# Gates behind the second expert layer, part of a rectified layer on VectorE, and a new channel order and place for the first attention projections

### What is the reference?

```python
def reference(x, txt, ...):
    h = _L0_tok_ref(x, ..., 4, 8)          # 4x4 patches of the image attend within the patch, 256 tokens of 64 channels
    h = concatenate([h, txt], axis=1)      # 384 tokens an image
    h = h + _L0_attn_ref(_layernorm(h), ...)   # differential attention, 16 heads of 16 channels
    h = h + _L0_ffn_ref(_layernorm(h), ...)    # shared MLP and 4 experts, the best 2 of them
    h = h + _L1_attn_ref(_layernorm(h), ...)
    h = h + _L1_ffn_ref(_layernorm(h), ...)
    return h

def _L1_ffn_ref(x, Wr, W1s, b1s, W2s, b2s, W1p, b1p, W2p, b2p):
    shared = gelu(x @ W1s + b1s) @ W2s + b2s
    rw = softmax(x @ Wr, axis=-1)
    topw, topi = top_k(rw, 2)
    topw = topw / sum(topw, axis=-1, keepdims=True)
    mask = sum(one_hot(topi, 8) * topw[..., None], axis=-2)
    h = gelu(einsum('bsd,edf->bsef', x, W1p) + b1p)
    priv = einsum('bsef,efd->bsed', h, W2p) + b2p
    routed = einsum('bsed,bse->bsd', priv, mask)
    return shared + routed
```

### Which lines change?

The column order of the query and key weights becomes channel by channel, eight heads at a time, and the DRAM scratch follows it: a load now takes eight heads of a channel in one piece. All eight projections of the first image go ahead of the last value loop, over seven banks instead of two; the first key projections of the patch stage come before the queries. In the token stage the second layer is no longer fed with gated tiles: each expert's two y tiles sum in a bank of their own (three banks in turn), VectorE multiplies that bank with the gate and adds it to a total, and the bias joins the transposes of the output. The slots go from three to two, the lag of y behind x from four tiles to two. The gates of both image pairs have buffers of their own and are loaded in four pieces a pair instead of eight. The choice of the two best experts is split into two steps that stand apart in the order. The first pair's second half of rectified first layers (f_l11:0) is made by VectorE instead of ScalarE.

```diff
-        sp.dma_start(scratch[:, t // 2, 8 * (t % 2):8 * (t % 2) + 8].rearrange("q m d n -> (m d) q n"), parts[:, t]).then_inc(in_dram[t // 2], 16)
+        sp.dma_start(scratch[:, t // 2, t % 2].rearrange("q p n -> p q n"), parts[:, t]).then_inc(in_dram[t // 2], 16)
 
     def load(side, groups):
 
         sp.wait_ge(in_dram[side], 32 * images_before + 32)
         for g in groups:
             part = (Q_PARTS, K_PARTS)[side][g]
-            sp.dma_start((qe, ke)[side][16 * g:16 * g + 16, :, :], scratch[part, side].rearrange("m d n -> d m n")).then_inc(done, 16)
+            sp.dma_start((qe, ke)[side][16 * g:16 * g + 16, :, :].rearrange("d (c m) n -> d c (m n)", c=2),
+                         scratch[part, side].rearrange("c (d m) n -> d c (m n)", m=8)).then_inc(done, 16)
...
-        front_ps = [(ahead_ps, stats_ps)[j % 2] for j in range(len(FRONT))]
+        front_ps = [ahead_ps, stats_ps, misc, bps[0], bps[1], kv_ps[0], kv_ps[1], ahead_ps]
+        rest = [front["rest"][0], front["rest"][1], tb[0][0], tb[0][1]]
...
-                        if c >= 2:
-
-                            pe.wait_ge(s["e_rest"], c - 1)
...
                     if name == "vg":
-                        pe.wait_ge(s["e_rest"], min(c + 3, 4))
-                        wait_for(pe, s["e_val"], c - 1)
...
+                        if pair < HALF and (n > 0 or pair > 1):
+                            keys(n, pair)
...
                             pe.wait_ge(s["tb"], HALF * n + HALF)
+                            if last:
+                                for j in range(len(FRONT)):
+                                    attention_front(j)
+                                pe.wait_ge(s["e_val"], 2)
                         else:
...
                             if last:
-                                for j in range(5):
-                                    attention_front(j)
+                                pe.wait_ge(s["e_rest"], 4)
...
-                        if last and pair < NT:
...
+                keys(0, 0)
+                keys(0, 1)
...
+                attention_front(2)
                 exponentials(1)
-                attention_front(2)
                 attention_mid(0)
                 attention_front(3)
+                attention_front(4)
                 attention_mid(1)
+                attention_front(5)
+                attention_front(6)
+                attention_mid(2)
                 values(1, 0)
-                attention_front(4)
-                attention_mid(2)
                 attention_mid(3)
+                attention_front(7)
                 for pair in range(1, HALF):
-                    attention_front(4 + pair)
...
                         attention_rest(1)
+                        attention_rest(2)
                     v.wait_ge(s["p1"], n + 1)
                     v.tensor_tensor(p2[:, :], p1[:, :], rp[:, :], ALU.mult).then_inc(s["p2"], 1)
                     if last:
-                        attention_rest(2)
                         attention_rest(3)
...
-NE, LAG = E1 + 1, 4
+NE, LAG = E1 + 1, 2
 EXPERT = (E1, *range(E1))
 UNITS = 2 * NE
-FIRST_LAYER, WEIGHTED, SECOND_LAYER = ([f"{step}{j}" for j in range(UNITS)] for step in "xmy")
+FIRST_LAYER, SECOND_LAYER = ([f"{step}{j}" for j in range(UNITS)] for step in "xy")
+SUMMED = [f"m{i}" for i in range(NE)]
...
-    f_l10:0 r0_wt:0 r0_ln:1 f_l11:0 f_l12:0 f_l20:0 f_l21:0 f_l22:0 f_pick:0 r0_hn:1 r0_norm:1 f_l3:0 r0_logits:1 f_out:0
-    f_l10:1 g_ln:0 f_l11:1 g_hn:0 g_norm:0 f_l12:1 g_gate:0 r0_top:1 f_l20:1 g_out:0 r1_ln:0 f_l21:1 f_l22:1 r0_wt:1 f_pick:1 r1_hn:0
-    r1_norm:0 f_l3:1 r1_logits:0 r1_top:0 x0:0 x1:0 x2:0 r1_wt:0 f_out:1 g_ln:1 y0:0 x3:0 y1:0 g_hn:1 g_norm:1 m2:0 m3:0 g_gate:1 x4:0 m4:0 y2:0
+    f_l10:0 f_l11:0 r0_wt:0 r0_ln:1 f_l12:0 f_l20:0 f_l21:0 f_l22:0 r0_hn:1 r0_norm:1 f_pick:0 r0_logits:1 f_l3:0 f_out:0
+    f_l10:1 g_ln:0 r0_rank:1 f_l11:1 g_hn:0 g_norm:0 f_l12:1 r0_top:1 g_gate:0 f_l20:1 g_out:0 r1_ln:0 f_l21:1 f_l22:1 r0_wt:1 f_pick:1
+    r1_hn:0 r1_norm:0 r1_logits:0 f_l3:1 r1_rank:0 r1_top:0 x0:0 x1:0 r1_wt:0 f_out:1 g_ln:1
 """
-BESIDE = {5: "g_out:1 r1_ln:1", 8: "r1_hn:1 r1_norm:1", 9: "r1_logits:1 r1_top:1", 12: "r1_wt:1", UNITS + 6: "x_out:0"}
+BESIDE = {4: "g_hn:1 g_norm:1", 5: "g_gate:1", 6: "g_out:1 r1_ln:1", 9: "r1_hn:1 r1_norm:1", 10: "r1_logits:1 r1_rank:1 r1_top:1", 14: "r1_wt:1",
...
-    done = set(order)
-    for t in range(5, len(tiles) + LAG):
+    sums = {}
+    for p in range(PAIRS):
+        for i in range(NE):
+
+            late = 7 + i if p == 0 and 0 < i < 4 else 0
+            sums.setdefault(max(UNITS * p + 2 * i + 1 + LAG, late), []).append("m%d:%d" % (i, p))
+    for t in range(2, len(tiles) + LAG):
         if t < len(tiles):
             order.append("x%d:%d" % tiles[t])
-            if tiles[t][0] > 1:
-                order.append("m%d:%d" % tiles[t])
-        if t - LAG >= 0 and "y%d:%d" % tiles[t - LAG] not in done:
-            order.append("y%d:%d" % tiles[t - LAG])
-        order += BESIDE.get(t, "").split()
+        order.append("y%d:%d" % tiles[t - LAG])
+        order += sums.get(t, []) + BESIDE.get(t, "").split()
     order.append("x_out:%d" % (PAIRS - 1))
     return [(step, int(n)) for step, n in (x.split(":") for x in order)]
 
...
-    SLOTS, GL, GW = 3, 5, 5
+    SLOTS, GL, BANKS = 2, 6, 3
...
+        ftotal, xtotal = sb("ftotal", [128, L]), sb("xtotal", [128, PAIRS, L])
+        term = [sb(f"term{k}", [128, L]) for k in range(2)]
...
-        gw = [sb(f"gw{k}", [128, PER, L]) for k in range(GW)]
-        wb = sb("wb", [128, E1, PER, L])
-        gates = nc.dram_tensor("k_gates", (PAIRS, E1, PER, L), F32, kind="Internal").ap()
+        wb = sb("wb", [128, PAIRS, E1, L])
+        gates = nc.dram_tensor("k_gates", (PAIRS, PER, E1, L), F32, kind="Internal").ap()
...
+        a_ps, o_ps = [ps(f"a{k}", [128, 512]) for k in range(BANKS)], ps("o", [128, 512])
...
-                        sp.dma_start(gates[p, :, i, :], wTf["r1"][32 * i:32 * i + E1, p, :]).then_inc(s["w_dram"], 16)
+                        sp.dma_start(gates[p, i], wTf["r1"][32 * i:32 * i + E1, p, :]).then_inc(s["w_dram"], 16)
                     sp.wait_ge(s["w_dram"], 32 * p + 32)
-                    for e in range(E1):
-                        wait_for(sp, s["gw"], 2 * E1 * (p - 1) + 2 * e + 2 if p else 0)
-                        sp.dma_start(wb[:, e], gates[p:p + 1, e].broadcast_to([128, PER, L])).then_inc(s[f"wb{e}"], 16)
+                    for g in range(2):
+                        for i, rows in enumerate(HALVES):
+                            sp.dma_start(wb[rows, p, 4 * g:4 * g + 4], gates[p, i:i + 1, 4 * g:4 * g + 4].broadcast_to([64, 4, L])).then_inc(s[f"wb{p}{g}"], 16)
...
                     if step in SECOND_LAYER:
                         j = int(step[1:])
-                        e, f = EXPERT[j // 2], j % 2
-                        if j < 2:
-                            used(pe, L_AT[FIRST_LAYER[j], n, 0])
-                        else:
-                            pe.wait_ge(s["gw"], 2 * E1 * n + j - 1)
-                        if j == 0:
-                            wait_for(pe, s["a_used"], n)
-                        src = gl[(UNITS * n + j) % GL] if j < 2 else gw[(2 * E1 * n + j - 2) % GW]
+                        e, f, at = EXPERT[j // 2], j % 2, NE * n + j // 2
+                        used(pe, L_AT[FIRST_LAYER[j], n, 0])
+                        if f == 0:
+                            wait_for(pe, s["a_used"], at - BANKS + 1)
                         for i, rows in enumerate(HALVES):
-                            mm = pe.matmul(a_ps[rows, 0:L], W("w2", 128 * e + C * f, C), src[:, i, :], start=(j == 0), stop=False)
+                            mm = pe.matmul(a_ps[at % BANKS][rows, 0:L], W("w2", 128 * e + C * f, C), gl[(UNITS * n + j) % GL][:, i, :],
+                                           start=(f == 0), stop=(f == 1))
                         mm.then_inc(s["x_l2"], 1)
-                        if j == UNITS - 1:
-                            used(pe, L_AT["r1_wt", n, 0])
-                            for i, rows in enumerate(HALVES):
-                                mm = pe.matmul(a_ps[rows, 0:L], Wr("bias1", QUARTERS[i], 0, 64), wTf["r1"][QUARTERS[i], n], start=False, stop=True)
-                            mm.then_inc(s["x_l2"], 1)
                     if step == "x_out":
-                        pe.wait_ge(s["a_used"], n + 1)
-                        to_tokens(step, n, xtotal)
+                        used(pe, L_AT["r1_wt", n, 0])
+                        wait_for(pe, s["o_used"], O_AT[step, n, 0])
+                        for j in range(NT):
+                            pe.matmul(o_ps[:, tile_of(j)], wTf["r1"][:, n, tile_of(j)], W("bias1", rows=64), start=True, stop=False)
+                            if j == 0:
+                                pe.wait_ge(s["xsum"], NE * n + NE)
```

(134 more changed lines are left out.)

1 line of the change is left out of this document (removed).

### What did one profiled run look like?

The page is one execution under the profiler, slowest core; times in us unless marked ns, Lnnn a source line. Parts: engine busy times, 40 slices in busy tenths (PEclk is TensorE's granted clock), DMA queues, the critical chain, the costliest instruction groups (busy, mean ns, idle before and its releaser), DMA issues. The chain is left out here.

```text
span 470.8 us, 8207 instructions; the slowest of 8 cores (465.3 to 470.8 us)
## 1 busy us (share of the span) xinstructions
PE 376.4 (80%) x2958; PEld 198.9 (42%) x2958; DVE 326.3 (69%) x652; ACT 260.5 (55%) x688; POOL 131.5 (28%) x97
## 2 busy tenths in 40 slices
PE   2597996915999988998899979982687677799995
PEld 1222222202656666575666657661423322333331
DVE  2548966725788979888998889979613834764552
ACT  2252215404789968996989868860254332254541
POOL 1392632501320045631369012725101101100000
PEclk9888578855799989999999989997599976979998
DMA  8963001990169004930189000000000004406200
GB/s 213 370 228 127 3 1 51 152 100 1 50 120 130 7 15 94 158 41 2 52 143 112 1 1 2 2 1 1 0 0 1 1 1 108 162 0 217 70 2 17
DMA packets 25260, 32.47 MB, mean 69 GB/s; under 512 B 3556, under 2 KB 22020, under 8 KB 24708
## 3 DMA queue, kind: packets, MB, share of 16 engines
q1 hardware_dynamic: 25220, 31.94, 32.1%
HBM read 26.77 MB, written 5.16 MB: 68 GB/s over the span
## 5 line engine op out<-in xcount | busy, mean ns | idle before, releaser
L1016 ACT ACTIVATE a_e<-a_s,a_nmx 128x384 f32<-128x384 f32 x192 | 111.4, 595 | 15.5 <-DVE a_nmx L1098 15.2
L1098 DVE TENSOR_REDUCE a_nmx<-a_s 128x2 f32<-128x768 f32 x96 | 91.2, 951 | 10.6 <-PE a_s L886 10.1
L896 PE MATMUL a_t<-w,a_e 128*128 128x128 f32 x576 | 87.0, 284 | 8.6 <-DVE a_dt L1126 7.0
L896 PEld LDWEIGHTS a_t<-w,a_e 128*128 128x128 f32 x576 | 68.8, 145 | 29.3 <-DVE a_dt L1126 11.4
L1126 DVE COPY a_dt<-a_t 128x384 f32<-128x384 f32 x96 | 51.8, 540 | 0.4 <-PE a_t L896 0.3
L1024 ACT COPY a_dt<-a_t 128x384 f32<-128x384 f32 x96 | 47.6, 496 | 7.0 <-PE a_t L896 6.8
L1797 DVE TENSOR_TENSOR k_gw<-k_gl,k_wb 128x768 f32<-128x768 f32 x32 | 30.2, 957 | 25.8 <-ACT k_gl L1743 22.5
L1743 ACT ACTIVATE k_gl<-k_l 128x768 f32<-128x768 f32 x36 | 28.9, 812 | 31.0 <-PE k_l L1654 30.9
L1016 ACT ACTIVATION_READ_ACCUMULATOR a_e<-a_s,a_nmx 128x1 f32 x192 | 41.6, 217 | 0.0
L886 PE MATMUL a_s<-n_ke,n_qe 96*128 96x384 bf16 x96 | 25.7, 353 | 16.8 <-SPq L810 11.8
L1654 PE MATMUL k_l<-k_hTr,w 64*128 64x384 f32 x144 | 35.2, 576 | 0.0
(11 more groups left out here) (352 smaller groups left out, 634.5 us busy)
## 6 DMA issues: line engine op xcount, KB each, us to landing
k_wb<-k_gates SPq DMA_DIRECT2D x16, 384.0 KB, 7.7
n_scratch<-n_parts SPq DMA_DIRECT2D x16, 288.0 KB, 2.9
w<-pack_dram SPq DMA_DIRECT2D x1, 3446.0 KB, 29.2
n_qe<-n_scratch SPq DMA_DIRECT2D x12, 192.0 KB, 7.2
n_ke<-n_scratch SPq DMA_DIRECT2D x12, 192.0 KB, 8.9
a_qe<-n_scratch SPq DMA_DIRECT2D x12, 192.0 KB, 7.2
a_ke<-n_scratch SPq DMA_DIRECT2D x12, 192.0 KB, 8.6
x_r<-x_dram SPq DMA_DIRECT2D x4, 512.0 KB, 9.6
```

Of the source, the lines that this page charges most:

```text
L896: mm = pe.transpose(t_ps[m][:, 128 * j:128 * j + 128], E[u % 3][:, m, 128 * j:128 * j + 128], W("ident"))
L1016: a = act.activation(E[u % 3][:, m, :], s_ps[u % 2][:, m, 0:L], ACT.Exp, bias=nmx[:, u % 4, m:m + 1], accum_out=Z[k][:, u, m:m + 1])
L1098: v.tensor_reduce(nmx[:, u % 4, :], s_ps[u % 2][:, :, 0:L], AX_X, ALU.max, negate=True).then_inc(s["mx"], 1)
```

### What were the times without the change?

| | |
|---|---|
| median of 3 runs | 473.42 us (473.13 to 483.89) |
| the profiled execution | 472.66 us; span 470.8 us on the slowest core (465.3 to 470.8) |
| granted TensorE clock, mean of that core | 0.877 |
| TensorE matmul busy | 376.4 us (80%) |
| VectorE busy | 326.3 us (69%) |
| ScalarE busy | 260.5 us (55%) |
| GpSimd busy | 131.5 us (28%) |
| patch stage, attention, token stage | 0 to 98 us, 109 to 337 us, 338 to 471 us |

### Faster or slower?

Faster: a run takes 2.5% less time than it did.

The changed kernel takes 461.88 us (median of 4 runs, 460.76 to 462.7) against 473.81 us: a ratio of 0.9747, 95% interval 0.9725 to 0.9769. The predicted time was 462.0 us. One of the four runs of the kernel before, 483.89 us, was in a slower state and is left out of the ratio. The time came out as forecast, but not from where the forecast had put it.

The account below looks back on a forecast made before the run. The prediction saw the largest hole ahead of attention, held by key loads, and the steady token stage bound by TensorE alone. It summed 473.4 - 8.5 - 2 - 1 = 462 us, expecting 462.0, between 456 and 469.

Parts of the forecast that it names:

- the hole ahead of attention: Between patch stage and attention: 6 KB pieces at about 300 GB/s land keys sooner, gaining 8 to 9 us.
- 2 from the token stage: Token stage: shorter waits ahead of the steady part, less the cost of two slots, net gain 2 us.
- a warmer clock: Start of attention: TensorE's clock, fallen to 0.50 in the hole, may give 1 us more.
- its rival: Loads ahead of attention: 16 target partitions set the rate, the hole stays, 3 us lost, 476 us; chance of slower 0.03.
- Moving the front projections ahead of the values: End of patch stage: delays the value loop's first pair and relieves the others, counted as zero.
- The steady part of the experts: Token stage: TensorE's alone, 20.0 of 20.0 us busy, so halving VectorE's gate work earns nothing.
- The waits ahead of the steady part: Token stage: 2.6 us for the norm, 3.1 us of VectorE for gate loads, partly one chain; net gain 2 us.
- the 3.5 us wait for the gates: Token stage: with two slots, one first-layer tile fewer fills this 3.5 us wait, a cost against the gain.
- The earlier ranking: Token stage, ahead of the steady part: ranking earlier helps the first chain by 1 to 2 us.

### Why the time was right and its parts were not

The predicted 462.0 us and the measured 461.9 agree by luck: two errors of about the same size had opposite signs. The forecast had 8.5 us from the hole ahead of attention, 2 from the token stage and 1 from a warmer clock. Measured were 2.5 us from the patch stage (all its edits alone: 473.8 to 471.3 us) and 9.4 from the token stage (471.3 to 461.9).

**The main cause of the gain** is the way into and through the first half of the experts, where TensorE hardly stands still any more and keeps its full clock. From the first expert tile to the last matmuls the kernel before took 82.6 us on its slowest core, 8.5 of them idle for TensorE, at a mean granted clock of 0.90; the changed kernel takes 73.5 us, 2.8 of them idle, at 0.99. Of the difference of 9.1 us, 5.7 are idle time and 3.4 are busy time, for nearly the same matmuls at a higher clock. Two edits carry it:

- *The router's logits of the first pair ahead of the third feed-forward layer.* Six small matmuls stood behind 5.7 us of other matmuls (mean granted clock 0.51 from 375.6 to 382.1 us); moved ahead, they let VectorE rank the experts meanwhile, and the gates are ready 0.1 us before the first expert tile starts instead of 5.6 us after it. Put back into the changed kernel this one swap costs 3.9 us (465.9 us). Made alone in the kernel before it gains 2.5 us (471.0 us, 95% interval 1.6 to 3.4 us).
- *The gates behind the second layer.* TensorE and VectorE do not need the loaded gates until the end of an expert. With TensorE made to wait for these loads ahead of the gated experts, the changed kernel took 468.2 us, by the ratios 6.0 more, of which 4.6 are the wait itself. That is the price of such a wait at this place, not the share of this edit in the gain. And with only the logits moved, the gates still multiplied in ahead of the second layer, TensorE waited 3.0 us for a norm of the other pair, then 1.0 for the first gated tile, while VectorE stood 4.0 us before the gate loads. In the changed kernel the wait for that norm is 0.5 us: TensorE has six expert tiles to do ahead of it instead of three, one of them of a gated expert. That this is why the swap alone gained less is read from the two traces, not tested.

The two edits were not run together without the rest of the token part (slots, lag, three banks, the split ranking, the first layers on VectorE), so how the 9.4 us divide beyond this was not shown.

Point by point:

1. **The hole ahead of attention: the place was right, the size wrong, and the failed step is the rate of the loads.** The forecast took 300 GB/s for pieces of 6 KB, from the first 30 us of the kernel, and so a gain of 8 to 9 us. In the changed kernel the loads moved 124 GB/s on the slowest core, against 114 with pieces of 768 bytes; over the eight cores it was 126 to 175 (median 149) against 110 to 157 (median 125). Attention started 4.0 us earlier in the median (108.4 to 104.4 us) and 2.8 in the mean of the cores. That the starting loads were fast had two possible reasons, long rows and all 128 partitions; the loads here share only the first. With each load spread over 96 partitions, in pieces of 2 KB, the rate was 184 to 322 GB/s, and on seven of eight cores the last loads no longer held attention up. So the rate was held mainly by the 16 partitions that a load fills, which the forecast had named as its rival but took for the weaker case; the rival's time, 476 us, was not met either, as the larger pieces still gained 2.5 us. The Trainium skill, SBUF — State Buffer, section Door 1: The DMA port swizzle, says that the rate depends on how many of 16 ports the partitions reach, and gives 104 GB/s for a transfer of 1 MiB to 16 partitions. The lowest rates of the small pieces, 110 to 116 GB/s, are near it, those of other cores and of the large pieces, up to 175, lie above it, and the step to 96 partitions goes its way.
2. **Even full rate would not have given 8 us.** The forecast took one core's hole for that of the kernel: from VectorE's last step to attention it was 11.3 us on the slowest core, but 4.5 to 13.1 over the cores, and the shortest that any core has with fast loads, the change of stage itself, is 2.8. With the fast loads attention started at 102.9 us in the median, 5.5 us earlier than before, and the whole kernel gained only 1.6 us more by the ratios, with intervals that overlap.
3. **Moving the front projections ahead of the values was counted as zero, and is.** With the layout alone the kernel took 471.3 us, with the whole patch part also 471.3 us. Behind the move the value matmuls ran at half clock: from 86 to 95 us the granted clock was 0.50 on all eight cores, before 0.63 to 1.00, and on the slowest core eight of them took 1.98 us, before 1.09. VectorE ended the stage later (101.1 us in the median, before 99.5).
4. **The microsecond for the clock at the start of attention did not come.** From its first matmul to the first of the token stage attention took 227.9 us before and 228.0 after, in the median of the cores. The granted clock stood at 0.50 from 98 to 102 us, ahead of attention, in both kernels.
5. **The steady part of the experts was right.** TensorE is busy 20.0 of 20.0 us from 430 to 450 us in both; VectorE's smaller gate work (47.7 to 31.6 us busy in the stretch of the experts) earns nothing there.
6. **The waits ahead of the steady part were named but priced far too low, at 2 us net for 9.4.** The failed step: the 3.5 us wait for the gates was treated as one that two slots instead of three would lengthen. The edited order had also moved the logits ahead of the third layer, so that the gates are there before the first tile and there is no wait to fill. And each wait was priced by its own length only; the lower clock behind the waits goes with 3.4 us more busy time over the stretch (the 33 us after 391 had a mean clock of 0.77 before, 1.00 after). The Trainium skill, TensorE: Matmul & The Clock Gate, section Part 1: The HAM clock gate, says that the clock gate knows only the half and the full rate, 1.2 and 2.4 GHz; the four matmuls of an expert tile's first layer agree, with 1.65 us behind the added wait for the gate loads and 0.92 in the changed kernel.
7. **The earlier ranking and the first layers on VectorE gained nothing where they act.** From the start of the token stage to the first expert tile it was 44.9 to 47.2 us on the cores before and 46.4 to 46.6 after, where 1 to 2 us had been counted less 1 for the slots. These edits were not run apart, so it stays open whether each does nothing or one pays for the other.

### What carries over to other kernels?

Price an expected transfer rate only by a transfer of the same shape on both sides: here the partitions of one load mattered more than an eightfold size of its pieces. In a stretch where a chain of small steps runs beside a full TensorE, look for the first small step that stands behind a long piece of work in the in-order queue; moving six matmuls forward was worth 2.5 us alone and 3.9 in the changed kernel, and a wait of TensorE costs its length and then the matmuls at half clock behind it. A total that comes out right is no proof of its terms: run the halves of a change apart.

### What did the runs show that was not expected?

Pieces of 6144 bytes instead of 768 raised the rate of loads to 16 partitions on the slowest core only from 114 GB/s to 124, and in the median of the cores from 125 to 149, though the number of pieces fell to an eighth. As soon as the loads reached 96 partitions, the cores read at 184 to 322 GB/s, all eight at the same time.

The cores of one execution did not all wait in the same place: in the kernel before, four stood 3.5 us before the gates and 1.6 to 1.8 before the next norm, the other four 1.5 to 1.6 and 3.0, and the whole token stage took 132.9 to 133.6 us on all of them.
